# The next batch's input turned in the banks of the transposed probabilities, with keys and values made in other steps

## What was changed

The transposes of the next batch's x leave places 0 and 1 of steps 23 to 30 and `j_ps`. They are made in steps 22 to 29, both halves at once behind the turns of the first two blocks, each in one of the two `t_ps` banks; three semaphores of their own order them. ScalarE copies both behind its second exponential, VectorE subtracts both behind its second mask, and the next turned block waits for that. With the banks free, keys, values and queries stand in other steps: key tile 0 in step 26 in two parts, the values two a step in steps 27 to 30, query tile 1 in step 0 of the next batch, query tile 13 wholly in step 21. Y is stored with its heads in the model's order, in two transfers, and Wo is then loaded as it lies in memory, in one transfer where there were two strided ones.

```diff
+        VALUES = {27: ((0, 0), (2, 1)), 28: ((0, 2), (2, 3)), 29: ((0, 4), (3, 5)), 30: ((0, 6), (1, 7))}
-        TURN0 = 23
+        TURN0 = 22
...
-                if s in (24, 25):
-                    found[2] = ("q", b, piece, a, z)
-                else:
-                    mid = (a + z) // 2
-                    found[1], found[2] = ("q", b, piece, a, mid), ("q", b, piece, mid, z)
+                mid = (a + z) // 2
+                found[1], found[2] = ("q", b, piece, a, mid), ("q", b, piece, mid, z)
...
+            if s == 0 and b:
+                found[0] = ("q", b, 1, 0, STEPS)
             if b + 1 < B:
-                t = s - TURN0
-                if 0 <= t < TB:
-                    found[0], found[1] = ("x", b + 1, 2 * t, 0, STEPS), ("x", b + 1, 2 * t + 1, 0, STEPS)
-                if 4 <= t < TB:
-                    found[2], found[3] = ("v", b + 1, 2 * t - 8, 0, STEPS), ("v", b + 1, 2 * t - 7, 0, STEPS)
-                if t == 3:
-                    found[2] = ("k", b + 1, 0, 0, STEPS)
+                if s == 26:
+                    found[0], found[2] = ("k", b + 1, 0, 0, STEPS // 2), ("k", b + 1, 0, STEPS // 2, STEPS)
+                if s in VALUES:
+                    for place, t in VALUES[s]:
+                        found[place] = ("v", b + 1, t, 0, STEPS)
                 if s == UNITS - 1:
-                    found[0] = ("k", b + 1, 1, 0, STEPS)
-                    found[1], found[2] = ("q", b + 1, 0, 0, STEPS), ("q", b + 1, 1, 0, STEPS)
+                    found[0], found[2] = ("k", b + 1, 1, 0, STEPS), ("q", b + 1, 0, 0, STEPS)
...
+        def x_bank(u, half):
+            return t_ps[(turns_before(u - 1) + min(turns_of((u - 1) % TB), 2) + half) % 2][:, :]
...
+                def turn_later(u, b, t):
+                    pe.wait_ge(xn_ready, TB * b + t + 1)
+                    for half in range(2):
+                        wait_taken(*turn_two_ago(u - 1, min(turns_of((u - 1) % TB), 2) + half))
+                        if t:
+                            pe.wait_ge(x_taken, x_half(b, 2 * t - 2 + half) + 1)
+                        for c in range(4):
+                            last = pe.transpose(x_bank(u, half)[:, bass.ts(c, P)],
+                                                xn[t % 2][:, bass.ts(4 * half + c, P)], ident[:, :])
+                        last.then_inc(x_full, 1)
...
+                    for step_no in (u, u + 1):
+                        b, t = step_no // UNITS + 1, turned_in(step_no % UNITS)
+                        if b < B and t is not None and (step_no == u or i >= 2):
+                            pe.wait_ge(x_taken, x_half(b, 2 * t + 1) + 1)
...
                     scores(b, s, 0)
                     turn_two(0)
+                    if b + 1 < B and turned_in(s) is not None:
+                        turn_later(u, b + 1, turned_in(s))
...
-                    sp.dma_start(Y[TB * b + qb, :, 2 * g:2 * g + 2, :],
-                                 y[u % 2][:, :].rearrange("p (k q) -> p k q", q=P)).then_inc(y_stored[u % 2], 16)
+                    for half in range(2):
+                        heads = head_of(g, 0, half) // 2
+                        sp.dma_start(Y[TB * b + qb, :, heads, :].rearrange("(r d) q -> d r q", r=2),
+                                     y[u % 2][HS * half:HS * half + HS, :].rearrange("d (r q) -> d r q", q=P)
+                                     ).then_inc(y_stored[u % 2], 16)
...
-                    if n % 2 == 0:
-                        sp.dma_start(raw[n % RAW][:, :], gate_w[bass.ts(n // 2, P), :]).then_inc(raw_loaded[n % RAW], 16)
-                    else:
-                        for half in range(2):
-                            sp.dma_start(raw[n % RAW][:, :].rearrange("p (m r h d) -> p h m r d", m=2, r=4, h=2)[:, half],
-                                         Wo[bass.ts(n // 2, P), :].rearrange("p (m h r d) -> p h m r d", m=2, h=2, r=4
-                                                                             )[:, half]).then_inc(raw_loaded[n % RAW], 16)
+                    src = (gate_w, Wo)[n % 2]
+                    sp.dma_start(raw[n % RAW][:, :], src[bass.ts(n // 2, P), :]).then_inc(raw_loaded[n % RAW], 16)
```

More of the change, by code:

```diff
@@ L332, in attend @@
         j_full, j_hi, j_taken = sem("j_full"), sem("j_hi"), sem("j_taken")
+        x_full, x_high, x_taken = sem("x_full"), sem("x_high"), sem("x_taken")
         scores_ready, masked, exp_done = sem("scores_ready"), sem("masked"), sem("exp_done")
@@ L385, in attend @@
                    8: (6, 0, STEPS), 9: (7, 0, 14), 10: (7, 14, STEPS),
-                   20: (12, 0, STEPS), 21: (13, 0, 12), 22: (13, 12, STEPS), 24: (14, 0, STEPS), 25: (15, 0, STEPS)}
+                   20: (12, 0, STEPS), 21: (13, 0, STEPS), 24: (14, 0, STEPS), 25: (15, 0, STEPS)}
         for s in range(12, 20):
@@ L437, in bank_of, with turned_in, x_half @@
             return early_banks[n % len(early_banks)][:, :] if n < EARLY else j_ps[:, :]
+        def turned_in(s):
+            return s - TURN0 if 0 <= s - TURN0 < TB else None
+        def x_bank(u, half):
+            return t_ps[(turns_before(u - 1) + min(turns_of((u - 1) % TB), 2) + half) % 2][:, :]
+        def x_half(b, n):
+            return 2 * TB * (b - 1) + n
         def v_parts(b, t):
@@ L494, in store_x @@
                 def store_x(b, t):
-                    sp.wait_ge(j_taken, NUMBER["x", b, 2 * t + 1] + 1)
+                    if b:
+                        sp.wait_ge(x_taken, x_half(b, 2 * t + 1) + 1)
+                    else:
+                        sp.wait_ge(j_taken, NUMBER["x", 0, 2 * t + 1] + 1)
                     for part, xs in enumerate((x_hi, x_lo)):
@@ L527, in _ @@
                                 v_weights(s - 24)
-                            if TURN0 <= s < TURN0 + TB:
-                                store_x(b + 1, s - TURN0)
-                            if s == TURN0 + TB - 1:
+                            if turned_in(s) is not None:
+                                store_x(b + 1, turned_in(s))
+                            if s == 30:
                                 wait_made("v", b + 1, TB - 1)
@@ L548, in _ @@
                 for n in range(2):
-                    sp.wait_ge(y_stored[n], 16 * B * UNITS // 2)
+                    sp.wait_ge(y_stored[n], 32 * B * UNITS // 2)
                 sp.wait_ge(xs_stored, 32 * B * TB)
@@ L584, in load_x @@
                 def load_x(b, t):
-                    if b or t >= 2:
-                        old = divmod(TB * b + t - 2, TB)
-                        pool.wait_ge(j_full, NUMBER["x", old[0], 2 * old[1] + 1] + 1)
+                    old_b, old_t = divmod(TB * b + t - 2, TB)
+                    if old_b > 0:
+                        pool.wait_ge(x_full, x_half(old_b, 2 * old_t + 1) + 1)
+                    elif old_b == 0:
+                        pool.wait_ge(j_full, NUMBER["x", 0, 2 * old_t + 1] + 1)
                     pool.dma_start(xn[t % 2], x[b, bass.ts(t, P), :]).then_inc(x_loaded[t % 2], 16)
@@ L657, in take_high @@
                         t, half = divmod(n, 2)
-                        if b and half == 0:
-                            act.wait_ge(xs_stored, 32 * TB * b)
                         dst, src = x_hi[:, 4 * half:4 * half + 4, bass.ts(t, P)], bank.rearrange("p (k n) -> p k n", n=P)
@@ L669, in take_high, with turned_high @@
                     act.activation(dst, src, ACT.Copy).then_inc(j_hi, 1)
+                def turned_high(u, b, n):
+                    t, half = divmod(n, 2)
+                    act.wait_ge(x_full, x_half(b, n) + 1)
+                    if half == 0:
+                        act.wait_ge(xs_stored, 32 * TB * b)
+                    act.activation(x_hi[:, 4 * half:4 * half + 4, bass.ts(t, P)],
+                                   x_bank(u, half).rearrange("p (k n) -> p k n", n=P), ACT.Copy).then_inc(x_high, 1)
                 def take_turned(u, i):
@@ L704, in step @@
                     exponentials(b, s, 1)
+                    if b + 1 < B and turned_in(s) is not None:
+                        for half in range(2):
+                            turned_high(u, b + 1, 2 * turned_in(s) + half)
                     take_place(0)
@@ L792, in turn, with wait_x @@
                     last.then_inc(j_full, 1)
+                def turn_later(u, b, t):
+                    pe.wait_ge(xn_ready, TB * b + t + 1)
+                    for half in range(2):
+                        wait_taken(*turn_two_ago(u - 1, min(turns_of((u - 1) % TB), 2) + half))
[5 more added lines that the diff above has]
+                        last.then_inc(x_full, 1)
+                def wait_x(b, n):
+                    if b:
+                        pe.wait_ge(x_taken, x_half(b, n) + 1)
+                    else:
+                        pe.wait_ge(j_taken, NUMBER["x", 0, n] + 1)
                 def v_proj(b, t):
                     wait_bank(("v", b, t))
-                    pe.wait_ge(j_taken, NUMBER["x", b, 2 * t + 1] + 1)
```

(24 more changed lines are left out.)

## What the kernel has to compute

```python
xn = layernorm(x)
q, k, v = xn @ Wq.T, xn @ Wk.T, xn @ Wv.T            # heads of 64; k and v: 4 heads
att = softmax(mask(q k^T / 8))                       # causal, window 512, first 4 keys always seen
s = (att @ v) @ Wo.T
thought = layernorm(xn)[:, -1] @ agg_w + agg_b       # one row of each batch
for _ in range(4):
    thought = thought + gelu(layernorm(thought) @ d1_w + d1_b) @ d2_w + d2_b
out = xn + sigmoid(xn @ gate_w + gate_b) * (thought @ bc_w + bc_b)
return x + s * silu(layernorm(out))
```

## Baseline

| | us |
|---|---|
| median of 3 runs (lowest to highest) | 2468.12 (2467.18 to 2472.5) |
| profiled execution | 2469.67 |
| its span | 2468.0 |
| TensorE busy | 2266.4 (92%) |
| VectorE busy | 1456.0 (59%) |
| ScalarE busy | 854.7 (35%) |
| mean granted TensorE clock | 0.951 |

### Profiler output for the unedited kernel

The page is one execution under the profiler, slowest core; times in us unless marked ns, Lnnn a source line. Parts: engine busy times, 40 slices in busy tenths (PEclk is TensorE's granted clock), DMA queues, the critical chain, the costliest instruction groups (busy, mean ns, idle before and its releaser), DMA issues. The chain is left out here.

```text
span 2468.0 us, 35588 instructions
## 1 busy us (share of the span) xinstructions
PE 2266.4 (92%) x13576; PEld 1668.7 (68%) x13576; DVE 1456.0 (59%) x3060; ACT 854.7 (35%) x1826; POOL 154.0 (6%) x376
## 2 busy tenths in 40 slices
PE   3799998799999789999878999996699999999998
PEld 2566665566666567666556666663588888888887
DVE  3545656436566544665644656663576667667666
ACT  2234554325455333545433445552311111111111
POOL 0100001000000000000100000000010001111000
PEclk6899999899999889999989999997699999999999
DMA  8583446533435633354654233443834333443331
GB/s 307 222 279 114 149 145 224 174 126 133 154 138 175 217 124 126 122 173 145 206 181 154 103 128 129 156 165 117 229 128 136 121 109 128 136 136 127 125 113 70
DMA packets 180348, 379.10 MB, mean 154 GB/s; under 512 B 35352, under 2 KB 117336, under 8 KB 164336
## 3 DMA queue, kind: packets, MB, share of 16 engines
q1 hardware_dynamic: 173168, 354.06, 42.7%
q0 software_dynamic: 5120, 16.85, 2.2%
q10 hardware_dynamic: 1920, 6.29, 0.8%
HBM read 297.37 MB, written 79.72 MB: 153 GB/s over the span
## 5 line engine op out<-in xcount | busy, mean ns | idle before, releaser
L821 PE MATMUL j_ps<-x_hi,w 128*128 128x512 f32 x1216 | 418.3, 413 | 30.7 <-DVE x_lo L1075 28.1
L678 ACT ACTIVATE pt<-t_ps 128x512 f32<-128x512 f32 x480 | 266.0, 595 | 469.3 <-PE t_ps L884 467.7
L687 ACT ACTIVATE probs<-probs,neg_max 128x644 f32<-128x644 f32 (+5 forms) x512 | 352.7, 694 | 55.7 <-DVE neg_max L1087 55.6
L1087 DVE CUSTOM_DVE_ANT_0 probs<-s_ps,mask 128x644 f32<-128x644 f32 (+5 forms) x512 | 316.6, 656 | 79.4 <-PE s_ps L860 75.1
L821 PEld LDWEIGHTS j_ps<-x_hi,w 128*128 128x128 f32 x1216 | 234.5, 195 | 84.8 <-DVE x_lo L1075 30.0
L884 PE MATMUL t_ps<-ident,probs 128*128 128x128 f32 x1920 | 271.5, 281 | 4.3 <-DVE probs L1104 2.2
L1450 PE MATMUL out_ps<-wo,by_hi 128*128 128x512 f32 x1024 | 273.7, 389 | 0.0
L860 PEld LDWEIGHTS s_ps<-k_hi,q 64*128 64x128 f32 x1536 | 145.6, 184 | 165.2 <-issue 93.7
L821 PE MATMUL j_ps<-x_lo,w 128*128 128x512 f32 x608 | 246.7, 406 | 0.0
L860 PE MATMUL s_ps<-k_hi,q 64*128 64x512 f32 (+4 forms) x1536 | 243.0, 351 | 3.8 <-DVE q L1075 1.4
L884 PEld LDWEIGHTS t_ps<-ident,probs 128*128 128x128 f32 x1920 | 209.9, 141 | 42.5 <-issue 15.0
(11 more groups left out here) (165 smaller groups left out, 2732.4 us busy)
## 6 DMA issues: line engine op xcount, KB each, us to landing
fw<-in_L_ffn_d_w_dram SPq DMA_DIRECT2D x128, 1024.0 KB, 5.0
w<-WT SPq DMA_DIRECT2D x48, 1024.0 KB, 5.0
xn<-in_L_attn_x_dram POOLq DMA_DIRECT2D x32, 512.0 KB, 4.3
XS<-x_hi SPq DMA_DIRECT2D x32, 512.0 KB, 6.0
XS<-x_lo SPq DMA_DIRECT2D x32, 512.0 KB, 6.5
Y<-y SPq DMA_DIRECT2D x128, 128.0 KB, 1.8
b_x<-in_L_attn_x_dram SPq DMA_DIRECT2D x32, 512.0 KB, 4.2
b_y<-Y SPq DMA_DIRECT2D x32, 512.0 KB, 6.3
```

Source lines behind the costliest of these rows:

```text
L678: act.activation(pt[:, m % PT_SLOTS, :, :], bank[:, :].rearrange("p (h q) -> p h q", q=P), ACT.Copy).then_inc(pt_ready, 1)
L687: act.activation(probs[:, slot, 0:width], probs[:, slot, 0:width], ACT.Exp, bias=neg_max[:, slot:slot + 1], scale=-1.0, accum_out=row_sum[ ...
L821: last = pe.matmul(bank_of((kind, b, n)), w[:, slot, wp * C + c * P:wp * C + c * P + P], xs[:, c, bass.ts(ch, BANK)], start=i == 0, stop=i ...
L1087: dve.tensor_tensor_reduce(out=probs[:, slot, 0:width], in0=s_ps[head % 2][:, 0:width], in1=m, scale=-SCALE, scalar=-NEG, op0=ALU.add, op1 ...
```

## Measured

The kernel now needs 4.3% less time.

The changed kernel takes 2364.43 us (median of 4 runs, 2360.78 to 2367.35), the kernel before, run beside it, 2469.26 us. The ratio is 0.9574 with a 95% interval of 0.9556 to 0.9591: 4.3% faster, 104.8 us. The profiled execution took 2364.85 us, its span is 2363.1 us and its mean granted clock 0.967 (before 0.951).

What follows compares the result with a forecast made beforehand. TensorE was taken to bound the kernel, idling and losing clock at the ends of batches. 2468 - 54 (idle) - 26 (clock) - 5 (last stage) = 2383 us, between 2345 and 2425.

Steps and rivals of the forecast that it cites:

- the idle time (54 us): Attention stage, turning steps: 2.9 us saved in each of 8 steps, 23 a batch, about 5 given back; 54 us in all.
- the clock (26 us): Ends of batches: granted clock 0.91 costs 39 us; with fewer gaps two thirds, 26 us, come back.
- the last stage: Preparation of the weights: Wo arrives whole instead of in runs of 64 numbers, shortening the stage by some 5 us.
- TensorE idles in the ends of the batches: Three stretches of 175 us: TensorE busy only 145.14, 146.27 and 145.60 us, leaving 88.0 us idle.
- The idle time comes from one bank: j_ps, turning step: the value product stands 4.24 us until VectorE writes x_lo, its subtraction behind mask, statistics and divide.
- The wait that goes away: Turning step shown: waits of 0.17 + 4.24 us for x go, as products no longer wait once turns use t_ps.
- The new wait: Turn of the third block waits for both halves of x: until 490.0, scores finished at about 488.5, so 1.5 us.
- 5 us a batch were given back: Steps 22 and 23 keep no projection, and step 0 asks for the query tile just made: about 5 us lost.
- The forecast's way to a slower kernel: Copies of x ahead of later masks and turned probabilities lengthen each step's chain by over 2.9 us: about 2485 us; slower 0.04.

## Review

### Why the prediction was right, and where its reading was not

The forecast was 2383 us with a range of 2345 to 2425; the kernel took 2364.4. Direction and range held. Of the three terms of the sum, the idle time (54 us) and the clock (26 us) were too small; the last stage was put at 5 us and gave 6 less 1.

The main cause of the 105 us is the order in which the second half of the next batch's x is emptied out of its bank. Before, ScalarE copied its high part behind its third exponential, and VectorE subtracted to get the low part behind the statistics of the next rows and the first divisions. TensorE waited for such low parts 79.8 us in all. The whole change made the attention stage 100 us shorter. In the kernel before with only these two places in the queues moved forward, x still in the one bank and everything else as it was, the attention stage became 73 us shorter (2399.2 us in all, from about 2470). In the changed kernel with only VectorE's second subtraction moved back to its late place, the waits were 80.7 us and the time 2464.0 us. The two banks together with the early emptying, in the old places, make 87 of the stage's 100 us: the banks, with the emptying that goes with them, add 14 us to the 73. The new places give the last 13 us; moved by themselves, as far as they can be, they give 3.

Point by point:

- "TensorE idles in the ends of the batches": right. It idled 88.0 us in the three stretches of 175 us that end a batch, and 20.0 us in the three of 160 us of the changed kernel.
- "The idle time comes from one bank": this reading gave the credit wrongly. The same paragraph had the cause in its other half, that the subtraction comes behind mask, statistics and divide. With the bank kept, and copy and subtraction moved, the wait of 4.24 us in the step that was read became 1.60; with the two banks and the subtraction late a wait was up to 5.01. The bank decides who waits, the queue decides for how long. The Trainium skill, "PSUM — Partial Sum Buffer", section "Engine vs sequencer instructions", says that "ScalarE/VectorE/GpSimdE queues are strict FIFO"; the trace of the changed kernel with the late subtraction agrees: it begins at 481.20, behind the statistics at 478.56 and the divisions at 480.26, though ScalarE had written its high part by 473.9.
- The wait that goes away was read from one step, 0.17 + 4.24 us, and taken for all 24. That would be 106 us, more than the 88.0 us of idle time; the mean was 79.8 / 24 = 3.3 us.
- The new wait was put at 1.5 us a step. With the banks in the old places it was 8.7 us in 13 waits, 0.7 each, and in the changed kernel 0.5 us in all. The estimate left out that TensorE now turns the second half before its scores (0.6 us), and that in four of the eight steps a product of about 3 us now stands between the turns of x and the scores. Both waits were put too high, and their difference, 2.9 us a step where 3.3 were saved, came out close by luck.
- 5 us a batch were given back for steps 22 and 23 and for the query tile in step 0. The wait for q in step 0 is 1.4 us (5.6 us in 4 waits, where the kernel before waited 4.0 us in 4 for its query tiles), and the 25 us around steps 22 and 23 hold 3.4, 2.9 and 3.0 us of idle in the three batches: about half of the 20 us that are left, but little more or less than stood there before (4.4, 1.9 and 3.6). So idle fell by 67.4 us, not 54; together with the two waits this is the term that was mis-sized.
- The clock was to give back two thirds of 39 us, 26. It gave 32.6 us: the same 10344 matmuls took 1529.78 and now 1497.16 us.
- The last stage was to gain 5 us by loading Wo whole. With Wo's strided load and Y's single store put back the preparation took 42 us at 288 GB/s, without them 36 us at 336 GB/s: 6 us, of which the rest of the last stage, 1 us longer, took one back. The Trainium skill, "DMA: Bandwidth & Descriptors", section "Specifications", gives 512 B as the least transfer for full rate; the runs of 64 numbers are 256 B, and the trace agrees in direction: the profile of the changed kernel counts 14,464 fewer packets under 512 B, and the rate rose by 17%.
- The forecast's way to a slower kernel, a longer chain through ScalarE and VectorE by the copies ahead of the later masks, did not come about. Both engines are busy as before and had room: VectorE 62% and ScalarE 36% of the span.

### What to carry to other kernels

When an engine waits for a buffer to be emptied, look first at what stands ahead of the emptying in the queue of the engine that does it. An instruction that frees a buffer for the bottleneck belongs before work that nobody waits for yet, such as statistics for a later tile; here this alone gave 73 of 100 us, without another buffer. Further buffers gave 14 us more on top of that, and nothing without it, since the next user of these buffers had to wait for the same late instruction.

### What the runs showed of the hardware that was not expected

The clock did not come back in step with the idle time. In the stretch from 440 to 500 us the granted clock was 0.86 in the kernel before, 0.97 with VectorE's subtraction of the second half of x moved forward, and 1.00 with ScalarE's copy moved forward too. TensorE idled 13.6, 10.6 and 5.1 us of it. These are the two kernels with moved emptying, first with VectorE's part alone:

```profile
440.00:500.00 60.00, 49.41 (x348) 36.27 (x341) 35.40 (x82) 27.02 (x61) 4.59 (x9) 0.97 0.48 152
```

```profile
440.00:500.00 60.00, 54.87 (x396) 40.65 (x396) 35.14 (x83) 23.76 (x54) 5.05 (x10) 1.00 0.49 152
```

The waits for the low part of x were at most 4.7, 2.8 and 2.0 us long in these three kernels. Over the whole attention stage, the step from the first to the second took 25.0 us of idle time and gave 11.0 us of clock, and that from the second to the third took 17.6 us of idle time and gave 19.4 us of clock. The step from the third to the changed kernel took 24.8 us more of idle time and gave only 2.2 us of clock; at 0.98 there was also little left to give. In the changed kernel with the second subtraction late, eight turns behind a pause of 5.01 us took 1.94 us where eight take 1.09 us in the changed kernel. The granted clock of that kernel behind the pause:

```profile
482.00:486.00 4.00, 3.98 (x15) 3.71 (x16) 0.00 (x0) 2.60 (x5) 0.00 (x0) 0.50 0.72 204
```

It is 0.50, the level of 1.2 GHz; over the 4 us before, in which TensorE ran no matmul, it was 0.71. So a pause of this length cost more than itself. That it is the length of the pauses, and not what else differs between these kernels, which sets what the clock gives back was not tried by itself.
